# Gathers unrolled, the pair relayout taken through a scratch tensor, and each engine's step reordered in a recommendation tower

## The edit

GpSimd's loop is written out for all 16 tiles, without the small gate operation ahead of each tile. For tiles 0 to 14, zt goes with 4 DMAs to a scratch tensor in device memory and comes back with 7 DMAs to zs, in place of 28 direct ones. In each step y1 runs one chunk behind y0 and Z two chunks, and the order of the work within a step changes on TensorE, ScalarE and VectorE; the Wl product and the dense layers are spread over other steps. The last tile has its own end: 28 direct DMAs on three queues, and Wl, norms and dense layers in pieces with the activations shared by ScalarE and VectorE. The diff, with declarations of semaphores and some small hunks left out:

```diff
@@ -50,14 +50,19 @@
 PAIR_PARTS.append((0, PROJ, PROJ, PAIR_CHUNKS, 0))
 
 ZS_PARTS = [(0, 3), (3, ZQ)]
-LAST_ON_POOL = [(j, cc) for j in range(QUAD) for cc in range(ZQ) if j == 3 or (j == 2 and cc >= 3)]
-ZS_DMAS = [QUAD * sum(lo <= cc < hi for _, _, _, cc, _ in PAIR_PARTS) for lo, hi in ZS_PARTS]
-LAST_POOL_DMAS = [sum(lo <= cc < hi and (j, cc) in LAST_ON_POOL for _, _, _, cc, _ in PAIR_PARTS for j in range(QUAD))
-                  for lo, hi in ZS_PARTS]
-WL_STEPS = {0: (0, 1), 1: (2, 3), 2: (4, 5)}
+ZS_READS = [sum(lo <= cc < hi for _, _, _, cc, _ in PAIR_PARTS) for lo, hi in ZS_PARTS]
+WL_STEPS = {0: (0, 1, 2), 1: (3,), 2: (4, 5)}
+
+LAST_MOVES = [(part, j) for part in sorted(PAIR_PARTS, key=lambda part: part[3]) for j in range(QUAD)]
+LAST_QUEUES = ["pool", "sp", "pool", "act", "sp", "pool", "sp", "pool"]
+LAST_ON = {name: [m for i, m in enumerate(LAST_MOVES) if LAST_QUEUES[i % len(LAST_QUEUES)] == name]
+           for name in ("sp", "act", "pool")}
+LAST_COUNT = {name: [16 * sum(part[3] == cc for part, _ in moves) for cc in range(ZQ)] for name, moves in LAST_ON.items()}
+LAST = TILES - 1
 
 TOP1_PAIRS = [(mo, kc) for mo in range(TOP1 // P) for kc in range(ZK + DK)]
-TOP1_STEPS = {5: TOP1_PAIRS[:7], 6: TOP1_PAIRS[7:14], 7: TOP1_PAIRS[14:]}
+TOP1_STEPS = {3: (TOP1_PAIRS[:2], TOP1_PAIRS[2:6]), 4: (TOP1_PAIRS[6:9], TOP1_PAIRS[9:14]),
+              5: (TOP1_PAIRS[14:16], TOP1_PAIRS[16:])}
 
 
...
@@ -259,12 +277,19 @@
         def is_chunk(s):
             return 0 <= s < TILES * CHUNKS if isinstance(s, int) else True
 
-        def finishes(t):
-
-            return exists(t) and not (isinstance(t, int) and t == TILES - 2)
-
         def is_last(t):
-            return isinstance(t, int) and t == TILES - 1
+            return isinstance(t, int) and t == LAST
+
+        def earlier(t):
+
+            return exists(t) and not is_last(t)
+
+        def last_move(queue, moves, name):
+            for (p0, n_p, q0, cc, row), j in moves:
+                n_q = PAIR_Q if cc < PAIR_CHUNKS else 2
+                queue.dma_start(zs[LAST % 2][row:row + n_p * n_q, cc, 32 * j:32 * j + 32],
+                                zt[LAST % 2][32 * j + p0:32 * j + p0 + n_p, q0:q0 + n_q, :]
+                                ).then_inc(last_z_in[name][cc], 16)
 
         def walk(engine, pair):
             pair(0)
@@ -272,8 +297,6 @@
             with engine.Fori(2, LAST_PAIR) as it:
                 pair(it)
             pair(LAST_PAIR)
-            pair(LAST_PAIR + 1)
-            pair(LAST_PAIR + 2)
 
 
...
@@ -311,24 +334,25 @@
                 if exists(t + 2):
                     sp.wait_ge(idx_ready, at_least(t + 1))
                     sp.dma_start(ids_raw[:, b, :], ids[t + 2]).then_inc(ids_in[b], 16)
-                if exists(t - 1):
+                if earlier(t - 1):
 
                     sp.wait_ge(zt_ready, at_least(t * CHUNKS))
+                    for part in range(2):
+                        sp.wait_ge(zs_in[1 - b][part], at_least((it + b - 1) * (16 * ZS_READS[part])))
+                    for j in range(QUAD):
+                        sp.dma_start(scratch[1 - b][:, :, 32 * j:32 * j + 32], zt[1 - b][32 * j:32 * j + 32, :, :]
+                                     ).then_inc(z_out[1 - b], 16)
+                    sp.wait_ge(z_out[1 - b], (it + b) * (16 * QUAD))
                     for p0, n_p, q0, cc, row in PAIR_PARTS:
                         n_q = PAIR_Q if cc < PAIR_CHUNKS else 2
                         part = 0 if cc < ZS_PARTS[0][1] else 1
-                        for j in range(QUAD):
-                            if not exists(t) and (j, cc) in LAST_ON_POOL:
-                                continue
-                            sp.dma_start(zs[1 - b][row:row + n_p * n_q, cc, 32 * j:32 * j + 32],
-                                         zt[1 - b][32 * j + p0:32 * j + p0 + n_p, q0:q0 + n_q, :]
-                                         ).then_inc(zs_in[1 - b][part], 16)
-
-            def pair(it):
-                for b in range(2):
-                    tile(it, b)
-
-            walk(sp, pair)
+                        sp.dma_start(zs[1 - b][row:row + n_p * n_q, cc, :],
+                                     scratch[1 - b][p0:p0 + n_p, q0:q0 + n_q, :]).then_inc(zs_in[1 - b][part], 16)
+
+            for t in range(TILES + 1):
+                tile(t // 2, t % 2)
+            sp.wait_ge(zt_ready, TILES * CHUNKS)
+            last_move(sp, LAST_ON["sp"], "sp")
             sp.wait_ge(y_ready, TILES)
             sp.dma_start(y, y_rows[:]).then_inc(y_out, 16)
             sp.wait_ge(y_out, 16)
@@ -336,16 +360,10 @@
 
         @block.gpsimd
         def _(pool):
-            def tile(it, b):
-                t = tile_no(it, b)
-                if not exists(t):
-                    return
-
-
-                pool.wait_ge(gate_set, 1)
-                pool.wait_ge(idx_ready, at_least(t + 1))
-                pool.wait_ge(gate_passed, at_least(t))
-                nc.gpsimd.tensor_tensor(gate[:, 1:2], gate[:, 0:1], gate[:, 0:1], ALU.add).then_inc(gate_passed, 1)
+            for t in range(TILES):
+                b = t % 2
+
+                pool.wait_ge(idx_ready, t + 1)
                 for i in range(BLOCKS):
                     for h in range(2):
...
@@ -354,22 +372,8 @@
                             bass.IndirectOffsetOnAxis(ap=idx[:, b, blk:blk + 1], axis=0),
                         ).then_inc(rows_in[b][i], 16)
 
-            def pair(it):
-                for b in range(2):
-                    tile(it, b)
-
-            walk(pool, pair)
-
             pool.wait_ge(zt_ready, TILES * CHUNKS)
-            b = (TILES - 1) % 2
-            for p0, n_p, q0, cc, row in PAIR_PARTS:
-                n_q = PAIR_Q if cc < PAIR_CHUNKS else 2
-                part = 0 if cc < ZS_PARTS[0][1] else 1
-                for j in range(QUAD):
-                    if (j, cc) in LAST_ON_POOL:
-                        pool.dma_start(zs[b][row:row + n_p * n_q, cc, 32 * j:32 * j + 32],
-                                       zt[b][32 * j + p0:32 * j + p0 + n_p, q0:q0 + n_q, :]
-                                       ).then_inc(last_z_in[part], 16)
+            last_move(pool, LAST_ON["pool"], "pool")
 
 
         @block.tensor
...
@@ -449,22 +453,20 @@
             pe.wait_ge(mix_sum_in, 16)
             pe.wait_ge(ws_lo_ready, 1)
 
-            def top1_blocks(kcs):
-
-                for mo in range(TOP1 // P):
-                    for kc in kcs:
-                        last = nc.tensor.matmul(last_top1[mo][:, 0:P], w1_sb[:, kc, mo * P:(mo + 1) * P],
-                                                top_in[:, kc, :], start=kc == ZK, stop=kc == ZK - 1)
+            def top1_matmul(pairs):
+                for mo, kc in pairs:
+                    last = nc.tensor.matmul(p_mlp[:, mo * P:(mo + 1) * P], w1_sb[:, kc, mo * P:(mo + 1) * P],
+                                            top_in[:, kc, :], start=kc == 0, stop=kc == ZK + DK - 1)
                 return last
 
-            def top2_matmul(t):
+            def top2_matmul(t, mo):
 
                 pe.wait_ge(h1_ready, at_least(t + 1))
-                for mo in range(TOP2 // P):
-                    for kc in range(TOP1 // P):
-                        last = nc.tensor.matmul(p_mlp[:, mo * P:(mo + 1) * P], w2_sb[:, kc, mo * P:(mo + 1) * P],
-                                                h1[:, kc, :], start=kc == 0, stop=kc == TOP1 // P - 1)
-                last.then_inc(top2_mm, 1)
+                for kc in range(TOP1 // P):
+                    last = nc.tensor.matmul(p_mlp[:, mo * P:(mo + 1) * P], w2_sb[:, kc, mo * P:(mo + 1) * P],
+                                            h1[:, kc, :], start=kc == 0, stop=kc == TOP1 // P - 1)
+                if mo == TOP2 // P - 1:
+                    last.then_inc(top2_mm, 1)
 
             def top3_matmul(t):
...
@@ -487,32 +489,58 @@
                                                 start=True, stop=True, tile_position=(0, 32 * j))
                 last.then_inc(z_ready, 1)
 
-            def step(it, b, k):
+            def before_z(it, b, k):
+
                 t = tile_no(it, b)
-                s = t * CHUNKS + k
-
                 if k % 2 == 1 and k < 7 and exists(t):
                     embed_transposes(t, b, (k + 1) // 2)
                 if k == 7 and exists(t + 1):
                     embed_transposes(t + 1, 1 - b, 0)
-
-                if k == 5 and exists(t - 2):
+                if k == 0 and exists(t - 2):
+                    wl_matmul(t - 2, 2)
+                if k in (6, 7) and earlier(t - 1):
+                    wl_matmul(t - 1, k - 6)
+                if isinstance(t, int) and t * CHUNKS + k in (6, 7, 8):
+                    fold_matmul(t * CHUNKS + k - 6)
+                if k == 1 and exists(t - 3):
+                    top3_matmul(t - 3)
+                if k == 2 and exists(t - 2):
                     pe.wait_ge(zn_ready, at_least(t - 1))
                     pe.wait_ge(y_ready, at_least(t - 2))
```

(396 more changed lines are left out.)

31 lines of the change are left out of this document (21 added, 10 removed).

## The computation

```
e = stack([tbl_n[ids[:, n]] for n in range(26)], axis=1)
x = layer_norm(dense_t @ Wd.T, gd, bd)
y = layer_norm(einsum('bnd,ed->bne', e, Ws), gs, bs)
y = einsum('bne,pn->bep', y, Wsi)
y = swapaxes(layer_norm(y, gsi, bsi), 1, 2)
T = concatenate([x[:, None, :], y], axis=1)
Z = einsum('bnd,bmd->bnm', T, T)
out = layer_norm(Z[:, TRIL_I, TRIL_J] @ Wl.T, gl, bl)   # 528 pairs to 512, 384 in use
h = concatenate([out * mask, dense_t], axis=1)
h = maximum(h @ W_top1 + b_top1, 0.0)
h = maximum(h @ W_top2 + b_top2, 0.0)
y = h @ W_top3
```

## The kernel as it stood

| | |
|---|---|
| runs | 610.15, 614.0, 615.57 us (median 614.0) |
| span of the profiled execution | 608.9 us |
| its own time | not listed apart from the runs above |
| PE / weight load / DVE / ACT / POOL busy | 536.3 / 468.3 / 456.9 / 443.4 / 405.4 us |
| PE instructions | 7518 |
| chain that ended last | PE 42%, POOL 23%, issue 12%, SyncE's queue 9%, DVE 6%, ACT 4%, DMA 2% |
| hardware DMA queue | 58704 packets, 13.93 MB, 11.2% of 16 engines |
| gather queue | 13664 packets, 13.79 MB, 12.0% |

### Its profile

One profiled execution on the slowest core, in us unless ns is written; L12 is line 12 of the kernel. 1 busy time (PEld: TensorE's weight loads), 2 busy tenths in 40 slices (PEclk: granted clock), 3 DMA queues, 4 the chain that ended last, 5 costly groups with the idle time before them and its releaser, 6 DMA issues.

```text
span 608.9 us, 21126 instructions
## 1 busy us (share of the span) xinstructions
PE 536.3 (88%) x7518; PEld 468.3 (77%) x7518; DVE 456.9 (75%) x1472; ACT 443.4 (73%) x1882; POOL 405.4 (67%) x447
## 2 busy tenths in 40 slices
PE   2478878999999979998889979999799999999876
PEld 1367667888887968888778968979688888889665
DVE  4387789888897868799587866979588888798511
ACT  1476878887887768788668857888587888798432
POOL 5777777777777777777777777777775777700120
PEclk9986999999999979999899998999799999999899
DMA  7311222222222222323122221222222222201010
GB/s 227 99 25 30 40 58 41 57 36 45 51 46 48 49 51 39 59 36 59 31 46 52 42 57 30 47 49 45 53 37 54 36 43 51 46 16 21 18 29 1
DMA packets 72453, 28.96 MB, mean 48 GB/s; under 512 B 60205, under 2 KB 65293, under 8 KB 72111
## 3 DMA queue, kind: packets, MB, share of 16 engines
q0 software_dynamic: 13664, 13.79, 12.0%
q1 hardware_dynamic: 58704, 13.93, 11.2%
HBM read 21.89 MB, written 0.01 MB: 36 GB/s over the span
## 4 chain that ended last, share of the span: by engine, by line
PE 42%; POOL 23%; issue 12%; SPq 9%; DVE 6%; ACT 4%; DMA 2%; another core or an unknown queue 0%; POOLq 0%; DVEq 0%; ACTq 0%
POOL emb L352 23%; PE p_y L512 11%; SPq L323 9%; PE p_out L424 8%; PE p_y L523 7%; PE p_mlp L546 6%; PE p_z L485 4%; PE p_emb L383 2%; PE p_mlp L465 2%; DVE y0s L901 2%; ACT y0sq L689 2%; DMA zs<-zt 1%; DVE nbuf L917 1%; PE p_out L395 1%; DMA emb<-in_rows,idx_sb 1%
## 5 line engine op out<-in xcount | busy, mean ns | idle before, releaser
L352 POOL DMA_INDIRECT emb<-in_rows,idx_sb x416 | 395.8, 951 | 125.0 <-issue 123.6
L512 PE MATMUL p_y<-mix_sb,y0s 105*128 105x128 f32 x1024 | 149.7, 290 | 16.9 <-issue 12.2
L901 DVE SCALAR_TENSOR_TENSOR y0s<-p_y,r_sb,gs_sb 104x128 f32<-104x128 f32 x512 | 144.2, 345 | 4.5
L512 PEld LDWEIGHTS p_y<-mix_sb,y0s 105*128 105x128 f32 x1024 | 130.4, 199 | 21.7 <-issue 13.9
L689 ACT ACTIVATE y0sq<-p_y 104x128 f32<-104x128 f32 x512 | 134.6, 281 | 14.6 <-PE p_y L523 7.2
L884 DVE TENSOR_REDUCE v_sb<-y1sq 128x16 f32<-128x512 f32 x128 | 87.2, 682 | 49.8 <-ACT y1sq L682 44.9
L689 ACT ACTIVATION_READ_ACCUMULATOR y0sq<-p_y 104x1 f32 x512 | 108.5, 212 | 0.4
L682 ACT ACTIVATE y1sq<-p_y 128x512 f32<-128x512 f32 x128 | 77.5, 606 | 40.3 <-PE p_y L512 39.1
L917 DVE TENSOR_TENSOR nbuf<-p_y,r_sb 128x512 f32<-128x512 f32 x128 | 88.5, 691 | 0.0
L523 PE MATMUL p_y<-ws_hi,emb_hi 128*104 128x256 f32 x256 | 85.4, 334 | 1.9 <-DVE emb_lo L790 1.8
L546 PE MATMUL p_mlp<-top_in,w_sb 128*128 128x128 f32 x600 | 76.5, 279 | 1.4 <-ACT top_in L676 1.2
(11 more groups left out here) (98 smaller groups left out, 730.4 us busy)
## 6 DMA issues: line engine op xcount, KB each, us to landing
emb<-in_rows,idx_sb POOLq DMA_INDIRECT x416
zs<-zt SPq DMA_DIRECT2D x251, 16.0 KB
zs<-zt SPq DMA_DIRECT2D x186, 8.0 KB
dense_x<-in_dense SPq DMA_DIRECT2D x16, 128.0 KB, 2.5
top_in<-in_dense SPq DMA_DIRECT2D x16, 128.0 KB
wl_raw<-in_wl_pairs SPq DMA_DIRECT2D x1, 1280.0 KB, 6.1
w_sb<-in_w SPq DMA_DIRECT2D x1, 1280.0 KB, 9.2
w_sb<-in_w SPq DMA_DIRECT2D x1, 512.0 KB, 10.3
```

Source lines behind the costliest of these rows:

```text
L352: nc.gpsimd.indirect_dma_start(emb[b][:, i, h, :], None, rows, bass.IndirectOffsetOnAxis(ap=idx[:, b, blk:blk + 1], axis=0),).then_inc(row ...
L512: last = nc.tensor.matmul(p_y1[m][:, g * P:(g + 1) * P], y0s[m][:, g, :], mix_sb[:].rearrange("r j p -> r (j p)"), start=True, stop=True)
L901: last = nc.vector.scalar_tensor_tensor(y0s[m][0:ROWS, g, :], p_y0[m][0:ROWS, g * E:(g + 1) * E], r0[:, m, g:g + 1], gs_sb[:], ALU.mult, A ...
```

## Forecast, written ahead of the run

Gathers (about 520 us) and TensorE bound it almost equally: last rows at 526 us, Z at 548, some 25 for the last tile's end, 573 span, 577 timed, plus 6 for lagging steps: 583 us, between 570 and 602.

## On the chip

Slower: a run takes 5.0% more time than it did.

The change made the kernel slower: 643.69 us (641.6 to 646.0) against 614.57 us, a ratio of 1.0495 with a 95% interval of 1.0447 to 1.0542. The profiled execution spans 642.1 us. First the page's parts 1, 4 and 5 of the kernel after.

A forecast was written before the change was run, and what follows sets the result against it.

The forecast's parts named there:

- if the steps then keep up with the gathers: Condition in the step loop: each step keeps pace with GpSimd's gathers, so the last rows land at about 526 us.
- TensorE's dense pace: TensorE in the steps: 526 instructions in 35 us, so 470 a tile take 31 us, just under 26 gathers.
- 6 us in all for steps that fall behind: Allowance added to the 577 us timed, since TensorE has hardly 1.5 us of slack a tile.
- Gathers: GpSimd's loop: one gather every 1.25 us, 416 in about 520 us, in any loop form; leaving out the gate saves perhaps 2 us.
- five or six steps from the last rows to the last Z: Drain after the gathers: steps of 4 us each, from last rows at about 526 us to Z finished at about 548 us.
- Relayout: Moving zt to zs: 11 DMAs on SyncE, an estimated 12 us at 0.6 us an issue and two landings, against 21 us.
- strongest way to the other side: Scratch round trip takes 17 us, not 12; ScalarE holds every step, about 4 us a tile; about 640 us; slower 0.06.
- The end: The last tile's own end, after the last Z: some 25 us where it took 33 us.
- The 4 us that the prediction added from the span to the timed value: Usual difference between profiled span and timed value: 573 us of span become 577 us timed.

## Looking back

### Why the prediction was wrong

**The main cause.** Steps got slower, 4.54 us against 4.25 us on average, because the new order within each engine's step closes a loop between ScalarE and VectorE. With the embedding split alone moved back to its early place the changed kernel took 619.0 us instead of 643.7 us, and TensorE's waits for emb_lo, the low part of that split, fell from 53.3 us to 1.6 us. What is left of the loop is the second norm's root at the head of ScalarE's step, which waits for a sum at the end of VectorE's step: with that sum also taken over a quarter of its columns the time fell on to 606.2 us, and three of the eight steps of a tile went from 3.66 to 3.27 us, by as much as the sum had got shorter (0.68 to 0.28 us). These two take back 37.5 of the 44.4 us between the changed kernel and the kernel before with the scratch relayout alone (599.3 us), or 5.6 of 6.4 percent by the ratios to the kernel before. The second is an upper bound for the order, as it also takes work off VectorE. The last 7 us, and the cost of the short distance, are not settled.

**The step that failed: "if the steps then keep up with the gathers".** The prediction took TensorE's dense pace (31 us a tile) and the gathers' (32.5 us) as the bounds of a step, and 6 us in all for steps that fall behind. With these 6 us the last Z would have been done at about 554 us; it was done at 609.8 us. The prediction looked at each engine's sum of work and not at the order in which the engines hand on to each other. In the kernel after, tiles pass at 36.3 us on average with no engine full: VectorE and ScalarE are busy 29.1 and 26.8 us of 36 in the stretch from 498 us. The chain shows y0, squares, root, y0s, sum, root, squares, root, y0s, emb_lo and y0 again, 8.43 us for two steps, where two gather-bound steps would be 8.1 us and TensorE needs 7.8.

Such a pace alone would be 33.7 us a tile, so the loop's length is not the whole loss. In a tile without a turn of the loop over pairs the kernel after takes 35.3 us, and TensorE is idle 3.3 us of it, 3.1 us of that in waits for emb_lo; in other steps, of up to 4.84 us, TensorE is full. With the scratch alone in the kernel before, the same tile takes 31.4 us, with TensorE idle 0.2 us. A step held by the loop can't lend its idle time to the full ones: that is read from these two tiles, and no run tests it by itself.

The same late split alone in the kernel before cost some 16 us by its ratio (624.1 us, ratio 1.0267, 1.0095 to 1.0439). So a late place costs in the old order too; whether it costs more in the new one is inside the noise.

**Gathers: right in price, wrong as the bound.** A gather still takes 0.94 us and leaves 0.3 us, written out or not. But the indices, which VectorE computes in step 6 of a tile, now came late with the steps: GpSimd waited 40.0 us for them, and the last gather started at 560.0 us, not at about 524 us (531.6 us before).

The prediction's next term, five or six steps from the last rows to the last Z, was too small as well, also where the gathers ran through. With the scratch alone the last gather started at 525.4 us and the last Z was done at 563.9 us; with the split early and the sum short it was 528.7 and 570.7 us. That is 38 and 42 us where the prediction had some 24, and eight or nine steps still had their root of y0's norm to come.

**Relayout: the gain was there, and was hidden by the steps.** The prediction put the round trip at 12 us. In the changed kernel SyncE's queue issues from 321.61 to 333.61 us for one tile, and ScalarE no longer waits for zs at all. SyncE's timeline of that tile:

```profile
321.61 3.51 SPq L343 DMA_DIRECT2D z_pairs<-zt  x4
329.28 4.33 SPq L349 DMA_DIRECT2D zs<-z_pairs  x7
```

Put alone into the kernel before, the scratch brought some 9 us by its ratio (599.3 us, ratio 0.9854, 0.9718 to 0.999), and ScalarE's waits for zs fell from 15.1 us to 0.9 us. The prediction's strongest way to the other side named about 640 us, close to what came, but by a round trip that holds ScalarE; that is refuted, with no wait for zs after and a gain where the scratch came alone. That number was near by accident.

**The end: mis-sized.** Some 25 us were expected behind the last Z; it took 32.3 us. The 4 us that the prediction added from the span to the timed value are 2 us here (642.1 and 644.07 us for the profiled execution). Four of the last tile's transfers are issued by ScalarE itself, from 610.24 to 613.53 us, and the back end of tile 14 stands behind them:

```profile
609.28 0.52 PE p_z L487 x32
...
612.93 0.60 ACTq L290
...
613.97 0.89 PE p_mlp L511 x3
...
616.09 6.14 PE p_mlp L458 x40
```

TensorE was busy 0.19 us of the 4 us from 610 us, and then had half its clock, and the dense product of tile 14 took 6.14 us where it had taken 4.73 us in the kernel before.

**What a page says of it.** Engines that take their queue in order are why a late place costs at all. The Trainium skill, "PSUM — Partial Sum Buffer", section "Engine vs sequencer instructions", calls the queues of ScalarE, VectorE and GpSimd strict FIFO. The trace agrees: in the kernel after, a y0 product begins at 325.27 us and its squares on ScalarE start only at 327.41 us, behind the root of the dense input's norm, for which VectorE has the variance ready at 327.19 us.
